# Gating in front of the low parts in three expert loops, and the first key units of an attention in two PSUM banks

## The chip, the cores and the metric

One core of one Trainium2 chip runs the whole program. The metric is the device time in microseconds of one launch, the median of several; lower is better. TensorE multiplies, ScalarE (ACT), VectorE (DVE) and GpSimd (POOL) do the elementwise work, SyncE (SP) issues nearly all transfers. Each engine has its own queue of instructions, which it works through in order, and waits at semaphores that the others raise.

## The reference

Four blocks of a gated cross-attention network on x of 4 x 256 tokens with 256 features. Each block is an attention and then a feed-forward step:

```python
x = x + tanh(g_xattn[i]) * xattn_i(layernorm(x), ...)
x = x + tanh(g_ffn[i])   * ffn_i(layernorm(x), ...)
```

The change touches three of the four feed-forward steps (blocks 0, 1 and 3), which are mixtures of experts, and the attention of block 1. An expert step is, for the routing weights `comb` of each token and expert:

```python
g = einsum('th,efh->tef', h, gate_w)
u = einsum('th,efh->tef', h, up_w)
a = silu(g) * u
routed = einsum('tef,te,ehf->th', a, comb, down_w)
```

Block 0 has 16 experts of width 128 and one shared expert, block 1 has 8 of width 512, block 3 has 16 of width 176 and a shared one of 352. The attention of block 1 has 16 heads of 128 features and no mask; its queries and keys are normalised per head:

```python
q, k, v = split_heads(h @ Wq), split_heads(ctx @ Wk), split_heads(ctx @ Wv)
q, k = rmsnorm(q, gq), rmsnorm(k, gk)
attn = softmax(q @ k.T * scale)
return (attn @ v) @ Wo
```

## The kernel before

**Number format.** A float32 product is made of three products of float32r parts: a value is split into a high part (an ACT copy that rounds) and a low part (value minus high part, on DVE or POOL), and `mm3` (L76 to L80) runs high x high (L78), low x high (L79) and high x low (L80). Splitting is most of what ACT, DVE and POOL do.

**Expert loops** (`ffn_phase`, L372). The expert features lie in blocks of 128: 17 blocks in block 0 of the network (tag f0), 32 in block 1 (f1), 25 in block 3 (f3). A *unit* is one block times one half of the tokens (512); `order` (L398) lists them: three blocks for both halves first, then both halves of each block, and where another phase follows, the last six blocks for half 0 and then for half 1. For unit n:

- TensorE: `project(n)` makes the gate product in PSUM bank 4 and the up product in bank 5 (12 matmuls of 512 columns). The gate product must find `silu_ready` of unit n-1, the up product must find `gated_ready` of unit n-1 (L550), since each has one bank. Then `add_y(m)` adds the down product of an older unit (6 matmuls).
- ACT: `gate_of` (silu), `split(b)` (the high part of a weight block that comes four units later, so in every second unit), `high(m)`.
- DVE: `low(m)`, `gate_up(n)` (silu x up, reading PSUM), `weigh(m)` (times the routing weights), for several units at once.
- POOL: `split(b)`, the low part of the weight block, right behind ACT's.

`done(n)` (L407) says which older units a step takes: none up to step 5, then two per step in steps 7 and 8, and from step 9 on `low` takes unit n-2, `weigh` unit n-1 and `add_y` unit n-3.

The DVE loop (L750 to L782) is, in its order: the centring (`early.centre`) and the epsilon (`early.eps`) of the *next* phase's norm of half 0, `low`, `gate_up`, then the norm of half 1 of *this* phase (`second`), routing, `weigh`. The early norm takes part in steps half_end[0]+4 to +8: TensorE means, DVE centre, ACT squares, TensorE variances, DVE epsilon, POOL inverse root, TensorE rows, DVE scale. In f0 (34 units, `half_end[0]` = 27) DVE centres in step 32; f1 has the same picture in steps 62 and 63. f3 has no following phase.

**The attention of block 1** (`xattn_phase` with tag x1, `normed` and `begun`, so that half 0 of its norm is already there). Keys are made in 32 units of 4 heads x 128 keys: `key_unit` (TensorE, product in bank 6), `copy_unit` (ACT copy to SBUF), `square_unit` (POOL), `sum_unit` (DVE), `reciprocal_unit` and `norm_unit` (POOL), `turn_unit` (TensorE transposes, into bank 6 again), `high_keys` (ACT), `low_keys` (DVE, which frees bank 6). Units 0 and 1 must be done before the first scores; unit 2 is begun in the opening and turned in the first step of the loop of heads. Beside them the opening does half 1 of the norm (`second`), the first projections of queries, and the first three blocks of weights (`prepare_vo`, `high_left`, `low_left`, `high_vo`, `low_vo`). Each engine has its order written out by hand: TensorE L1048 to L1062, ACT L1178 to L1193, DVE L1323 to L1342, POOL L1443 to L1456. Bank 2 belongs to the scores of even heads, which do not begin before the opening is over.

Of the kernel before, what the change touches and what calls it, by code (L numbers as in the profile page):

```python
# [70 lines left out]
def f32(ap):  # L71

    return ap.bitcast(F32)
# [298 lines left out]
def ffn_phase(k, tag, kind, widths, shared, blocks, gate, weights, router, bias, begun, following):  # L372
# [115 lines left out]
    with nc.Block() as block:  # L488
# [219 lines left out]
        def _(dve):  # L708
# [41 lines left out]
            for n in range(units + 2):  # L750
                if following and n == half_end[0] + 5:
                    early.centre(dve, k)
# [5 lines left out]
                if n < units:  # L758
                    gate_up(n)
# [45 lines left out]
def xattn_phase(k, tag, normed, gate, weights, key_weights, gq, gk, begun):  # L805
# [73 lines left out]
    k_ps = k.bank[6].rearrange("p (h n) -> p h n", h=4)  # L879
# [5 lines left out]
    def vo_ps(p):  # L885

        n = 7 if not normed else 0 if p >= EARLY else 4 + p % 2
        return k.bank[n].rearrange("p (h n) -> p h n", h=2)

# [5 lines left out]
    with nc.Block() as block:  # L895
# [17 lines left out]
        def _(pe):  # L913
# [23 lines left out]
            def key_unit(u):  # L937
# [4 lines left out]
                need(pe, k_copied, u)  # L942
                need(pe, keys_lo_ready, 2 if u == 2 else u - 1)
                tile = (2 * b + t) * P
                pe.matmul(k.bank[6], k.ctx32[:, tile:tile + P], wk[:, g * 4 * HD:(g + 1) * 4 * HD], start=True,
                          stop=True).then_inc(k_made, 1)

            def turn_unit(u):
                pe.wait_ge(k_normed, u + 1)
                pe.wait_ge(k_copied, 2 if u < 2 else min(units, u + 2))  # L950
                need(pe, keys_lo_ready, u)
                for h in range(4):
                    last = pe.transpose(k_ps[:, h, :], k_n[:, h, :], k.ident[:, :])
# [94 lines left out]
            if begun:  # L1048
                second.means(pe, k)
                key_unit(0)  # L1050
                second.variances(pe, k)
                project(0)
                key_unit(1)
                second.rows(pe, k)
                prepare_vo(0)
                turn_unit(0)
                project(1)
                stats(0)
                prepare_vo(1)
                turn_unit(1)  # L1060
# [52 lines left out]
        def _(act):  # L1113
# [14 lines left out]
            def copy_unit(u):  # L1128
                act.wait_ge(k_made, u + 1)
                need(act, k_normed, u - 1)  # L1130
                act.activation(k_sb[u % 2][:, :, :], k_ps, ACT.Copy).then_inc(k_copied, 1)

            def high_keys(u):
# [5 lines left out]
                act.activation(keys_t[0][:, 4 * g:4 * g + 4, t * P:(t + 1) * P], k_ps, ACT.Copy, scale=gains[:, 0:1])\  # L1139
# [38 lines left out]
            if begun:  # L1178
                second.squares(act)
                copy_unit(0)  # L1180
                high_left(0)
                high_left(1)
                copy_q(0)
                copy_unit(1)
                high_left(2)
                second.high(act, k)
                high_vo(0)
                high_keys(0)
                copy_q(1)
                high_vo(1)  # L1190
                high_keys(1)
# [36 lines left out]
        def _(dve):  # L1228
# [19 lines left out]
            def low_keys(u):  # L1248
# [3 lines left out]
                dve.scalar_tensor_tensor(keys_t[1][:, out[0], out[1]], k_ps, gains[:, 0:1],  # L1252
# [70 lines left out]
            if begun:  # L1323
# [3 lines left out]
                    .then_inc(gains_ready, 1)  # L1327
                sum_unit(0)
                second.eps(dve)
                low_q(0)  # L1330
                sum_unit(1)
                second.scale(dve)
# [1670 lines left out]
```

## Time and profile before

| | us |
|---|---|
| median of 3 runs | 1965.73 |
| lowest, highest | 1954.64, 1968.82 |
| the profiled execution | 1954.06 |
| its span, first to last instruction | 1952.1 |

In the span f0 lies at about 100 to 297 us, the attention of block 1 at 297 to 625, f1 at 625 to 942, and f3 at 1687 to 1952. The expert loops proper run from about 117, 630 and 1690 us. Times in the rows are us from the span's start; PE is the matmuls of TensorE, PEld its weight loads, which run just ahead of them. `[idle before <-releaser]` is how long an engine had nothing to do before the instruction and what ended that.

### The profile page before, as it was taken

The numbers are of one execution on the slowest core, as the hardware profiler recorded it, in microseconds if no ns is written. First come the engines' busy times: TensorE is split into PE (matmuls) and PEld (weight loads), VectorE is DVE, ScalarE is ACT, GpSimd is POOL, SyncE is SP. The second block draws the span as 40 slices with busy tenths as digits, with TensorE's granted clock in tenths as the row PEclk, the third lists the DMA queues.
The fourth block names the chain that finished last, engine by engine and source line by source line (L and its number), as shares of the span: only waits on it lengthen the run. The fifth ranks groups of instructions, "written<-read, shape, count | busy, mean of one in ns | idle before, by whom it ended". The sixth has DMA issues, their size and how long they took to land. (4 is left out here: it accounts for less than half of the span.)

```text
span 1952.1 us, 28425 instructions
## 1 busy us (share of the span) xinstructions
PE 1721.3 (88%) x9695; PEld 1390.7 (71%) x9708; DVE 1264.1 (65%) x2417; ACT 818.5 (42%) x1727; POOL 367.3 (19%) x318
## 2 busy tenths in 40 slices
PE   4379997999998999999778777799979999879998
PEld 3257775899998777777544445588869999757776
DVE  4644655888885455565566534888868888555554
ACT  1223324777765333332135442333236666423332
POOL 0012305554542121221210001022100000111120
PEclk7669998999998899999887677999989999989999
DMA  2013303000000112120100001011030000133330
GB/s 81 1 42 125 135 1 129 3 2 2 1 2 31 55 51 71 51 79 1 52 2 5 4 4 54 9 33 33 8 114 17 2 2 2 42 88 107 101 116 22
DMA packets 26587, 81.83 MB, mean 42 GB/s; under 512 B 4906, under 2 KB 5802, under 8 KB 25684
## 3 DMA queue, kind: packets, MB, share of 16 engines
q1 hardware_dynamic: 25732, 78.90, 12.4%
q8 instruction: 79, 1.29, 0.3%
q10 hardware_dynamic: 720, 1.18, 0.2%
q14 instruction: 56, 0.46, 0.1%
HBM read 78.58 MB, written 1.48 MB: 41 GB/s over the span
## 5 line engine op out<-in xcount | busy, mean ns | idle before, releaser
L736 DVE TENSOR_TENSOR f_a_lo<-f_act,f_a_hi 128x512 fp32r<-128x512 f32 x142 | 169.3, 1195 | 248.2 <-ACT f_a_hi L642 248.1
L78 PE MATMUL psum<-h_hi,f_w_hi 128*128 128x512 f32 x592 | 249.7, 422 | 20.6 <-DVE f_gated L718 16.7
L633 ACT ACTIVATE f_silu<-psum 128x512 f32<-128x512 f32 x148 | 88.4, 598 | 405.2 <-PE psum L80 405.1
L79 PE MATMUL psum<-h_hi,f_w_lo 128*128 128x512 f32 x592 | 241.0, 407 | 0.0
L80 PE MATMUL psum<-h_lo,f_w_hi 128*128 128x512 f32 x592 | 240.2, 406 | 0.0
L692 POOL TENSOR_TENSOR f_w_lo<-f_raw,f_w_hi 128x768 fp32r<-128x768 f32 x74 | 136.6, 1849 | 476.6 <-ACT f_w_hi L627 476.6
L78 PEld LDWEIGHTS psum<-h_hi,f_w_hi 128*128 128x128 f32 x592 | 115.8, 196 | 71.7 <-DVE f_gated L718 39.3
L718 DVE TENSOR_TENSOR f_gated<-f_silu,psum 128x512 f32<-128x512 f32 x148 | 100.2, 678 | 60.6 <-PE psum L80 60.6
L80 PEld LDWEIGHTS psum<-h_lo,f_w_hi 128*128 128x128 f32 x592 | 115.8, 196 | 28.8
L79 PEld LDWEIGHTS psum<-h_hi,f_w_lo 128*128 128x128 f32 x592 | 116.0, 196 | 25.1 <-issue 0.5
L78 PE MATMUL psum<-f_a_hi,f_w_hi 128*128 128x512 f32 x296 | 118.2, 399 | 5.6 <-DVE f_a_lo L736 5.6
L79 PE MATMUL psum<-f_a_hi,f_w_lo 128*128 128x512 f32 x296 | 116.1, 392 | 0.0
L80 PE MATMUL psum<-f_a_lo,f_w_hi 128*128 128x512 f32 x296 | 116.0, 392 | 0.0
L2181 DVE TENSOR_REDUCE r_top<-psum 128x4 f32<-128x1024 f32 x64 | 75.4, 1219 | 47.5 <-PE psum L1934 47.1
L642 ACT ACTIVATE f_a_hi<-f_act 128x512 fp32r<-128x512 f32 x142 | 88.7, 626 | 31.2 <-DVE f_act L730 24.2
L2054 ACT ACTIVATE r_probs<-psum 128x1024 f32<-128x1024 f32 x64 | 65.0, 1023 | 84.6 <-PE psum L1958 84.6
L730 DVE TENSOR_TENSOR f_act<-f_gated,f_spread 128x512 f32<-128x512 f32 x142 | 96.2, 681 | 4.7 <-DMA f_spread<-f_stored_rows 4.7
L1320 DVE TENSOR_TENSOR x_pt_lo<-psum,x_pt_hi 128x512 fp32r<-128x512 f32 x128 | 87.4, 683 | 11.7 <-ACT x_pt_hi L1158 11.3
L78 PE MATMUL psum<-x_z_hi,x_vo_hi 128*128 128x256 f32 x256 | 83.6, 326 | 0.8 <-DVE x_z_lo L1258 0.6
L1171 ACT ACTIVATE x_probs<-psum,x_shift,x_rrms 128x256 f32<-128x256 f32 x128 | 71.5, 568 | 28.0 <-DVE x_shift L1297 28.0
L1158 ACT ACTIVATE x_pt_hi<-psum 128x512 fp32r<-128x512 f32 x128 | 76.8, 600 | 14.4 <-PE psum L990 8.0
L990 PE MATMUL psum<-ident,x_probs 128*128 128x128 f32 x512 | 79.5, 278 | 1.6 <-DVE x_probs L1311 1.2
(398 smaller groups left out, 4579.3 us busy)
## 6 DMA issues: line engine op xcount, KB each, us to landing
f_raw<-in_f_w SPq DMA_DIRECT2D x74, 384.0 KB, 3.1
f_spread<-f_stored_rows SPq DMA_DIRECT2D x31, 512.0 KB, 4.2
x_raw<-in_x_w SPq DMA_DIRECT2D x8, 768.0 KB, 4.4
l_raw<-in_l_w SPq DMA_DIRECT2D x14, 384.0 KB, 3.1
x_raw<-in_x_w SPq DMA_DIRECT2D x8, 640.0 KB, 4.5
f_spread<-f_stored_rows SPq DMA_DIRECT2D x4, 448.0 KB, 6.7
f_spread<-f_stored_rows SPq DMA_DIRECT2D x4, 384.0 KB, 4.4
f_spread<-f_stored_rows SPq DMA_DIRECT2D x4, 320.0 KB, 4.4
```

The source lines that it names most:

```text
L78: pe.matmul(out, w_hi, v_hi, start=first, stop=False)
L79: pe.matmul(out, w_lo, v_hi, start=False, stop=False)
L80: return pe.matmul(out, w_hi, v_lo, start=False, stop=last)
L633: act.activation(silu[j % 2][:, :], g_ps(j)[:, :], ACT.Silu).then_inc(silu_ready, 1)
L642: act.activation(a_hi[j % 3][:, :], (act32[j % 3] if weighted[j] else gated[j % RING])[:, :], ACT.Copy)\
L692: pool.tensor_tensor(w_lo[b % SLOTS][:, :], raw[b % RAWS][:, :], f32(w_hi[b % SLOTS][:, :]), ALU.subtract).then_inc(w_lo_ready, 1)
L718: dve.tensor_tensor(gated[j % RING][:, :], silu[j % 2][:, :], u_ps(j)[:, :], ALU.mult)\
L730: dve.tensor_tensor(act32[j % 3][:, :], gated[j % RING][:, :], spread[fill % FILLS][:, cols], ALU.mult)\
L736: dve.tensor_tensor(a_lo[j % 3][:, :], (act32[j % 3] if weighted[j] else gated[j % RING])[:, :], f32(a_hi[j % 3][:, :]), ALU.subtract).the ...
L990: last = pe.transpose(t_ps[:, kt, t * P:(t + 1) * P], probs[j % 3][:, t, kt * P:(kt + 1) * P], k.ident[:, :])
L1158: act.activation(pt_hi[j % 2][:, :, :], t_ps, ACT.Copy).then_inc(pt_hi_ready, 1)
L1320: dve.tensor_tensor(pt_lo[j % 2][:, :, :], t_ps, f32(pt_hi[j % 2][:, :, :]), ALU.subtract)\
```

## The change

In the DVE loop of all three expert phases `gate_up(n)` moves to the front of the step, ahead of `early.centre`, `early.eps` and `low`. In the opening of the attention of block 1 key unit 1 gets bank 2, so that it can be made and turned beside unit 0; on all four engines the work on the two key units is moved ahead of the later steps of half 1's norm (`rows`, `scale`, `high`, `low`, `roots`), and the low part of weight block 0 goes from POOL to DVE.

```diff
@@ ffn_phase, DVE @@
             for n in range(units + 2):
+                if n < units:
+                    gate_up(n)
                 if following and n == half_end[0] + 5:
                     early.centre(dve, k)
                 if following and n == half_end[0] + 6:
                     early.eps(dve)
                 if n != 5:
                     for m in range(done(n), done(n + 1)):
                         low(m)
-                if n < units:
-                    gate_up(n)
                 if begun and n == 0:
                     second.eps(dve)
@@ xattn_phase @@
-    k_ps = k.bank[6].rearrange("p (h n) -> p h n", h=4)
+    def kb(u):
+        return k.bank[2] if u == 1 else k.bank[6]
+    def k_ps(u):
+        return kb(u).rearrange("p (h n) -> p h n", h=4)
@@ key_unit and turn_unit, TensorE @@
-                need(pe, k_copied, u)
-                need(pe, keys_lo_ready, 2 if u == 2 else u - 1)
+                if u >= 2:
+                    pe.wait_ge(k_copied, u)
+                    pe.wait_ge(keys_lo_ready, u - 1)
...
-                pe.wait_ge(k_copied, 2 if u < 2 else min(units, u + 2))
-                need(pe, keys_lo_ready, u)
+                pe.wait_ge(k_copied, u + 1 if u < 2 else min(units, u + 2))
+                if u >= 2:
+                    pe.wait_ge(keys_lo_ready, u)
@@ opening, TensorE @@
                 key_unit(0)
+                key_unit(1)
                 second.variances(pe, k)
                 project(0)
-                key_unit(1)
-                second.rows(pe, k)
                 prepare_vo(0)
                 turn_unit(0)
+                prepare_vo(1)
+                turn_unit(1)
                 project(1)
                 stats(0)
-                prepare_vo(1)
-                turn_unit(1)
+                second.rows(pe, k)
                 key_unit(2)
                 prepare_vo(2)
@@ opening, ACT @@
                 copy_unit(0)
                 high_left(0)
+                copy_unit(1)
                 high_left(1)
                 copy_q(0)
-                copy_unit(1)
+                high_vo(0)
+                high_keys(0)
+                high_vo(1)
+                high_keys(1)
+                copy_q(1)
                 high_left(2)
                 second.high(act, k)
-                high_vo(0)
-                high_keys(0)
-                copy_q(1)
-                high_vo(1)
-                high_keys(1)
                 copy_unit(2)
                 high_vo(2)
@@ opening, DVE @@
+                dve.wait_ge(left_hi_ready, 1)
+                dve.tensor_tensor(left_lo[:, 0:2, :], raw[0][:, :, 0:D], f32(left_hi[:, 0:2, :]), ALU.subtract)\
+                    .then_inc(left_lo_ready, 1)
                 sum_unit(0)
-                second.eps(dve)
                 low_q(0)
                 sum_unit(1)
-                second.scale(dve)
+                second.eps(dve)
                 low_vo(0)
                 dve.wait_ge(gains_ready, 1)
                 low_keys(0)
-                second.low(dve, k)
-                low_q(1)
                 low_vo(1)
                 low_keys(1)
+                low_q(1)
                 copy_stats(0)
+                second.scale(dve)
                 low_vo(2)
+                second.low(dve, k)
                 sum_unit(2)
@@ opening, POOL @@
             square_unit(0)
-            low_left(0)
+            square_unit(1)
             reciprocal_unit(0)
-            second.roots(pool, k)
             norm_unit(0)
-            square_unit(1)
             reciprocal_unit(1)
             norm_unit(1)
             low_left(1)
+            second.roots(pool, k)
             low_left(2)
             square_unit(2)
```

## Rows read from the trace of the kernel before

**Rows 1.** The page: busy time of the engines; two DVE groups of section 5.

```profile
PE 1721.3 (88%) x9695; PEld 1390.7 (71%) x9708; DVE 1264.1 (65%) x2417; ACT 818.5 (42%) x1727; POOL 367.3 (19%) x318
...
L736 DVE TENSOR_TENSOR f_a_lo<-f_act,f_a_hi 128x512 fp32r<-128x512 f32 x142 | 169.3, 1195 | 248.2 <-ACT f_a_hi L642 248.1
...
L718 DVE TENSOR_TENSOR f_gated<-f_silu,psum 128x512 f32<-128x512 f32 x148 | 100.2, 678 | 60.6 <-PE psum L80 60.6
```

**Rows 2.** Busy time by stretch (us; then PEclk, DMA share, GB/s): f1's loop, x1's opening.

```profile
697.76:885.62 187.86, 181.31 (x756) 140.11 (x756) 107.77 (x127) 65.89 (x108) 42.55 (x23) 1.00 0.19 63
...
302.94:328.90 25.96, 18.84 (x81) 14.23 (x81) 12.41 (x22) 10.69 (x20) 14.54 (x14) 0.74 0.41 133
```

**Rows 3.** Waits, in total, times, longest: windows of f0, f1 and f3, in this order.

```profile
PEld psum L78 <- DVE f_gated L718: 6.2, 11, 0.7
...
PEld psum L78 <- DVE f_gated L718: 17.8, 26, 1.0
...
PEld psum L78 <- DVE f_gated L718: 15.3, 19, 1.9
```

**Rows 4.** Timeline (start, duration) of two units of f1, all engines.

```profile
760.38 0.50 PE L78 MATMUL psum<-h_hi,f_w_hi 128*128 128x512 f32 x1 [0.31 <-DVE f_gated L718]
...
765.84 0.39 PE L80 MATMUL psum<-h_lo,f_w_hi 128*128 128x512 f32 x1
...
766.28 1.85 POOL L692 TENSOR_TENSOR f_w_lo<-f_raw,f_w_hi 128x768 fp32r<-128x768 f32 x1 [7.10 <-ACT f_w_hi L627]
...
766.75 1.93 DVE L736 TENSOR_TENSOR f_a_lo<-f_act,f_a_hi 128x512 fp32r<-128x512 f32 x1 [3.24 <-ACT f_a_hi L642]
...
768.60 0.67 DVE L718 TENSOR_TENSOR f_gated<-f_silu,psum 128x512 f32<-128x512 f32 x1
768.62 0.39 PE L80 MATMUL psum<-h_lo,f_w_hi 128*128 128x512 f32 x1
...
769.33 0.50 PE L78 MATMUL psum<-h_hi,f_w_hi 128*128 128x512 f32 x1 [0.31 <-DVE f_gated L718]
```

**Rows 5.** Timeline of PEld, f0 behind its last weight split: six units apart.

```profile
250.90 0.19 PEld L80 LDWEIGHTS psum<-f_a_lo,f_w_hi 128*128 128x128 f32 x1
...
276.06 0.19 PEld L80 LDWEIGHTS psum<-f_a_lo,f_w_hi 128*128 128x128 f32 x1
```

**Rows 6.** Timeline of x1's opening: a DVE instruction with a PSUM input beside POOL.

```profile
315.54 2.50 POOL L1412 TENSOR_TENSOR x_left_lo<-x_raw,x_left_hi 128x512 fp32r<-128x512 f32 x2
...
316.12 0.69 DVE L1237 TENSOR_TENSOR x_vo_lo<-psum,x_vo_hi 128x512 fp32r<-128x512 f32 x1 [1.61 <-ACT x_vo_hi L1126]
```

**Rows 7.** Timelines of DVE, PE, ACT, PEld and POOL: end of f0.

```profile
279.13 1.22 DVE L243 TENSOR_TENSOR cen<-x,psum 128x1024 f32<-128x1024 f32 x1 [1.47 <-PE psum L238]
...
287.64 0.69 DVE L736 TENSOR_TENSOR f_a_lo<-f_act,f_a_hi 128x512 fp32r<-128x512 f32 x1 [2.49 <-ACT f_a_hi L642]
...
281.48 0.40 PE L80 MATMUL psum<-h_lo,f_w_hi 128*128 128x512 f32 x1
...
293.41 0.47 PE L78 MATMUL psum<-f_a_hi,f_w_hi 128*128 128x512 f32 x1 [0.71 <-DVE f_a_lo L736]
...
281.53 1.05 ACT L248 ACTIVATE sq<-cen 128x1024 f32<-128x1024 f32 x1
...
282.88 1.99 PEld L254 LDWEIGHTS psum<-mean_w,sq 128*128 128x128 f32 x16
...
285.23 1.01 POOL L264 TENSOR_TENSOR rstd<-var,minus_half 128x4 f32<-128x4 f32 x1 [41.46 <-DVE var L260]
```

**Rows 8.** Timelines of DVE and PE: x1's opening.

```profile
305.36 0.66 DVE L1326 SCALAR_TENSOR_TENSOR x_gains<-x_gain 128x1 f32<-128x1 f32 x1 [4.57 <-DMA x_gain<-in_x_gk]
...
317.67 1.09 PE L953 MATMUL psum<-ident,x_k_n 128*128 128x128 f32 x4 [3.22 <-DVE x_keys_t_lo L1252]
320.86 2.04 PE L945 MATMUL psum<-x_wk,ctx_raw 128*128 128x512 f32 x2 [2.10 <-DVE x_keys_t_lo L1252]
...
328.90 0.66 PE L953 MATMUL psum<-ident,x_k_n 128*128 128x128 f32 x4 [1.80 <-POOL x_k_n L1430]
```

More of the change, by code:

```diff
@@ L941, in key_unit @@
                     pe.wait_ge(wk_loaded, 16)
-                need(pe, k_copied, u)
-                need(pe, keys_lo_ready, 2 if u == 2 else u - 1)
+                if u >= 2:
+                    pe.wait_ge(k_copied, u)
+                    pe.wait_ge(keys_lo_ready, u - 1)
                 tile = (2 * b + t) * P
-                pe.matmul(k.bank[6], k.ctx32[:, tile:tile + P], wk[:, g * 4 * HD:(g + 1) * 4 * HD], start=True,
+                pe.matmul(kb(u), k.ctx32[:, tile:tile + P], wk[:, g * 4 * HD:(g + 1) * 4 * HD], start=True,
                           stop=True).then_inc(k_made, 1)
@@ L949, in turn_unit @@
                 pe.wait_ge(k_normed, u + 1)
-                pe.wait_ge(k_copied, 2 if u < 2 else min(units, u + 2))
-                need(pe, keys_lo_ready, u)
+                pe.wait_ge(k_copied, u + 1 if u < 2 else min(units, u + 2))
+                if u >= 2:
+                    pe.wait_ge(keys_lo_ready, u)
                 for h in range(4):
-                    last = pe.transpose(k_ps[:, h, :], k_n[:, h, :], k.ident[:, :])
+                    last = pe.transpose(k_ps(u)[:, h, :], k_n[:, h, :], k.ident[:, :])
                 last.then_inc(k_turned, 1)
@@ L1130, in copy_unit @@
                 need(act, k_normed, u - 1)
-                act.activation(k_sb[u % 2][:, :, :], k_ps, ACT.Copy).then_inc(k_copied, 1)
+                act.activation(k_sb[u % 2][:, :, :], k_ps(u), ACT.Copy).then_inc(k_copied, 1)
             def high_keys(u):
@@ L1138, in high_keys @@
                 need(act, scores_ready, HEADS * (b - 1) + 4 * g + 4 if b else 0)
-                act.activation(keys_t[0][:, 4 * g:4 * g + 4, t * P:(t + 1) * P], k_ps, ACT.Copy, scale=gains[:, 0:1])\
+                act.activation(keys_t[0][:, 4 * g:4 * g + 4, t * P:(t + 1) * P], k_ps(u), ACT.Copy, scale=gains[:, 0:1])\
                     .then_inc(keys_hi_ready, 1)
@@ L1251, in low_keys @@
                 out = slice(4 * g, 4 * g + 4), slice(t * P, (t + 1) * P)
-                dve.scalar_tensor_tensor(keys_t[1][:, out[0], out[1]], k_ps, gains[:, 0:1],
+                dve.scalar_tensor_tensor(keys_t[1][:, out[0], out[1]], k_ps(u), gains[:, 0:1],
                                          f32(keys_t[0][:, out[0], out[1]]), ALU.mult, ALU.subtract)\
```

## The prediction

> **What bounds the kernel now.** I read the page's busy line first: the matmuls are busy for 88% of the span, DVE for 65% [rows 1]. So the question for each touched stretch is whether TensorE waits there, and for whom. The busy time by stretch says that f1's loop is TensorE's: 181.31 of 187.86 us busy, at a granted clock of 1.00, while the opening of the attention has 18.84 of 25.96 us and a mean clock of 0.74 [rows 2]. The waits then name one thing in the loops: the weight load of an up product waits for `f_gated`, 6.2 us in f0, 17.8 in f1, 15.3 in f3, together 39.3 us in 56 waits [rows 3]. The timeline shows how one comes about [rows 4]. The up product of unit n ends at 765.84 + 0.39 = 766.23, and `gate_up(n)` could run then. But DVE has `low(n-2)` in front. It starts at 766.75 and takes 1.93 us, because POOL's subtraction for the weight block (766.28, 1.85 us) is running; it ends 0.55 us after POOL's. The gating starts at 768.60, and the next up product at 769.33, although the gate product before it issued its last matmul at 768.62 and the next one should have followed 0.23 us later, at 768.85. The mean of 1195 ns over the 142 low parts [rows 1] is the same thing seen from afar: a mixture of 0.69 us ones and 1.93 us ones.
>
> **What one wait costs.** Two units take 769.33 - 760.38 = 8.95 us with one weight split among them [rows 4]. Behind f0's last split six units take 276.06 - 250.90 = 25.16 us, so two take 8.39 [rows 5]. The loss is 0.56 us per pair. The load's idle time in such a wait is 0.74 us, so I take 0.18 off each wait to get from idle time to loss: 39.3 - 56 x 0.18 = 29.2 us. That is all there is to win in the loops from this wait.
>
> **Part 1, the gating in front.** In unit n the gating now starts at about 766.26 and ends 0.68 later, at 766.94, 1.9 us before the up product wants it. `low(n-2)` starts at 766.86 instead of 766.75 and still ends at about 768.68, since POOL's end decides. It is needed by `add_y(n-2)`, which comes after the gate and up products of the next unit: at 768.85 + 1.39 = 770.24. The slack is 1.6 us. `weigh(n-1)` now runs from 768.60, 0.6 us earlier than before. So nothing queued behind the gating becomes late, and the wait goes. In the units without a split `low` is 0.6 us later than now and has over 2 us of slack. What is not in the rows of f1 is whether a gating that runs *beside* POOL is slowed too: it does now, and did not before. The nearest row is a DVE subtraction of the same size with one input in PSUM, which started inside a 2.50 us stretch of POOL and took 0.69 us [rows 6]. The upper bound is the low part's 1.93 us: then the gating would end where the low part ends now, at 768.68, still 0.17 before it is wanted, and the low part at 769.3, 0.9 before it is wanted. Both ends give the 29.2 us.
>
> The Trainium skill (SBUF — State Buffer, section "Who interferes with whom") says that VectorE and GpSimd hold a shared port pair exclusively, whoever issues first, and that a `tensor_tensor` contends with GpSimd's reads when both its inputs are in SBUF. By that rule the gating, with one input in PSUM, is free, and the low part, with both in SBUF, is held in full; the sum would be 29.2 us as well. The 0.69 and 1.93 us of rows 6 and 4 agree. The rule would speak against the change if a DVE instruction with two SBUF inputs now came ahead of POOL's and held up the weights; `weigh` starts 2.3 us after POOL's in the new order, so it does not.
>
> **What Part 1 adds.** `gate_up` also goes ahead of `early.centre` and `early.eps`, and these feed three other engines. In f0, step 32, the centring ran at 279.13, long before the up product of that step ended at 281.48 + 0.40 = 281.88 [rows 7]. Now it waits: gating 281.91, centring 0.60 later, at 282.51, done at 283.73. ACT's squares, which ran at 281.53 for 1.05, end at 284.81. TensorE has the variances behind them: their loads began at 282.88 and cannot begin before 284.87, so TensorE stands for 2.0 us, and what follows it, unit 33 above all, is 2.0 us late [rows 7]. In step 33 the epsilon waits for that unit's gating, to about 290.5; POOL's root (1.01 us, 0.24 after the epsilon's start [rows 7]) ends at 291.75, and the rows stand for another 0.9 us. That wait doesn't add up with the last one: the end of the loop hangs on DVE. Counted from the end E of the last up product (287.87 now, 289.87 then), the chain is gating E + 0.03, epsilon E + 0.63, low E + 0.72, weigh E + 1.32, ACT's high part E + 2.03, low E + 2.70, weigh E + 3.30, scale E + 3.90, low E + 5.04, and the last down product at E + 5.78 = 295.65. Now it starts at 293.41, which is E + 5.54: today the first low part is at 287.64, in front of the gating [rows 7]. So f0 ends 2.2 us later, and f1, which has the same end, too. f3 has no early norm, only the chain of low and weigh behind the last gating, and loses some 0.25 us. Together 4.7 us. If the 2.0 us were hidden after all it is 0.7; if the rows' wait came on top, 6.5.
>
> **Part 2, the attention's opening.** Today key unit 1 waits for bank 6: TensorE stands 3.22 us before turning it (317.67) and 2.10 us before key unit 2 (320.86), both times for `low_keys`; the loop then waits for unit 2's turn at 328.90 [rows 8]. In the new order I laid out each engine's queue. Key units 0 and 1 follow each other from 302.94 to 305.75 at the low clock. DVE is at the gains at 305.36 as now; the moved low part of weight block 0 costs it 0.68 us, and it is in front of `sum_unit(0)`, but POOL's 1.27 us for the same work go, and the square of unit 1 (1.04) comes ahead of POOL's reciprocal of unit 0. So unit 0 is normed at 310.5, and unit 1 at 314.7. Turn 1 goes at 314.8, 2.9 us earlier than now; `low_keys(1)` ends at 317.4. Then half 1's norm, which was ahead, is on the way: root 315.9 to 316.9 behind POOL's `low_left(1)`, rows 317.5, scale 318.3 to 319.5, ACT's high part to 320.6, and behind it on ACT the copy of unit 2 (its product is there at 320.0), to 321.1. On DVE `low_vo(2)` and the norm's low part stand in front of `sum_unit(2)`: sum 323.8 to 324.7, POOL 324.8 to 326.9. Turn 2 goes at 326.9 instead of 328.90: 2.0 us won, not the 5.3 us of the two waits, because the norm of half 1 is late next. The first scores come 2.7 us earlier but the loop goes by turn 2. Bounds: nothing won, if the norm's low part collides with POOL (a 1.2 us instruction, held for a further 1.0), to 3.5 us, if TensorE's clock rises earlier in the opening (0.74 on the mean now [rows 2]).
>
> **Sum.** -29.2 + 4.7 - 2.0 = -26.5 us. The profiled execution took 1954.06 us, just below the lowest run shown; it would take 1927.6. The median of the runs shown is 1965.73, 11.7 above it, and the terms are stalls, which a slower run has as well. I forecast against the median: 1965.7 - 26.5 = 1939.2 us.
>
> **The rivals.**
> - *The loop's wait is another's.* If the gating is only the last of two that come together (the weight block's low part from POOL, say), the wait stays and only Part 1's cost and Part 2 are left: +4.7 - 2.0, 1968.4 us, no change. For it: POOL's subtraction is in every one of these pairs. Against it: that subtraction ends at 768.13, 0.5 us before the gating starts, and serves a block four units ahead [rows 4]. 10%.
> - *The wait moves to the early norm for more than I count, or half of the waits stay,* for instance because `low` grows late in the catch-up of steps 6 to 8, where two older units are taken per step. With 10 us less won: 1949. For it: the chain through DVE, ACT, TensorE, DVE, POOL and TensorE is new in its order. Against it: each link has a duration in the rows. 12%.
> - *Slower, through TensorE's clock.* The new stall of 2.0 us at the ends of f0 and f1, and other idle times in the opening, could bring the granted clock to its lower level, 1.2 of 2.4 GHz, and keep it there. Each microsecond of dense work then costs one more. It decides from 26.5 us of dense work at the lower level; with 50 us it is 1965.7 + 23.5 = 1989. For it: the opening's mean clock of 0.74 follows its waits. Against it: f1's loop with its 22 waits has 1.00 [rows 2]. 3%.
> - The rest, 75%, is the forecast.
>
> **How the numbers follow.** About 1%, 19.7 us, is what a measurement of this kernel can tell from no change. The forecast's own terms range from 29.2 - 6.5 + 0 = 22.7 to 29.2 - 0.7 + 3.5 = 32.0 us won; against the median that is 1934 to 1943. The runs of before spread from 1954.64 to 1968.82, and a median of three can fall at either end: 1928 at the lower, 1946 at the upper. With the second rival on one side and the best case from the lowest run on the other the range is 1924 to 1952; the first and the third rival, 13%, are left out. Faster by over 1% is the forecast and a part of the second rival, 79%; within 1% the first and the rest of the second, 17%; slower 4%.
>
> **What the profile after would show.** The wait of L78's load for `f_gated` falls from 39.3 us to under 2; two units of f1 take 8.39 us, with and without a split; L718 keeps 0.68 us though it now runs beside POOL, and the long low parts of 1.93 us shrink to about 1.8 but stay as many. At the ends of f0 and f1 the variances (L254) wait some 2.0 us for ACT's squares, which come right behind a later centring (L243). In the opening turn 1 comes some 3 us earlier after the phase's start, turn 2 some 2 us. I am wrong if the pairs keep 8.95 us, if L718 takes over 1 us often, or if another wait of about 0.5 us per pair appears, on `f_a_lo` above all.

## The result, and the profile after

The changed kernel takes 1945.46 us in the median of 7 runs (1930.56 to 1953.76); the kernel before, run beside it, 1965.73 in 7 runs (1954.64 to 1970.46). The ratio is 0.9886, with a 95% interval of 0.9841 to 0.9930: 1.1% faster. The profiled execution took 1930.56 us, its span is 1928.7 where it was 1952.1, and the mean granted clock is 0.918 in both. So the two profiles, 23.4 us apart, can be laid beside each other.

The page of the kernel after: the busy line, and the two DVE groups that answer to [rows 1].

```profile
PE 1708.5 (89%) x9695; PEld 1394.8 (72%) x9708; DVE 1254.2 (65%) x2418; ACT 814.5 (42%) x1727; POOL 367.6 (19%) x317
...
L718 DVE TENSOR_TENSOR f_gated<-f_silu,psum 128x512 f32<-128x512 f32 x148 | 101.6, 688 | 301.8 <-ACT f_silu L633 225.7
...
L736 DVE TENSOR_TENSOR f_a_lo<-f_act,f_a_hi 128x512 fp32r<-128x512 f32 x142 | 159.2, 1124 | 4.4 <-ACT f_a_hi L642 4.3
```

The gating has the same length (688 ns, 678 before), the low parts are a little shorter (1124 ns, 1195 before), and the low part's 248 us of idle time ahead are now the gating's: DVE waits in front of the first instruction of its step, whichever that is. That DVE is idle as long as before says nothing of the gain.

The busy time by stretch of the kernel after, for the two windows of [rows 2] (columns: PE, PEld, DVE, ACT, POOL busy, PEclk, DMA share, GB/s):

```profile
302.94:325.72 22.78, 18.25 (x80) 14.24 (x80) 11.03 (x23) 12.78 (x26) 13.41 (x14) 0.75 0.45 148
697.76:885.62 187.86, 187.86 (x808) 151.33 (x807) 110.05 (x135) 67.13 (x113) 43.22 (x24) 1.00 0.18 59
```

In f1's loop TensorE is now busy for 187.86 of 187.86 us, where it was 181.31. In the three loops' windows TensorE no longer waits for `f_gated` anywhere [rows 3]. The timeline of the kernel after, one unit with a weight split and the next load that answers to it two units on:

```profile
763.36 1.86 POOL L692 TENSOR_TENSOR f_w_lo<-f_raw,f_w_hi 128x768 fp32r<-128x768 f32 x1 [6.53 <-ACT f_w_hi L627]
...
763.41 0.69 DVE L718 TENSOR_TENSOR f_gated<-f_silu,psum 128x512 f32<-128x512 f32 x1 [2.30 <-ACT f_silu L633]
764.02 1.76 DVE L736 TENSOR_TENSOR f_a_lo<-f_act,f_a_hi 128x512 fp32r<-128x512 f32 x1
765.70 0.68 DVE L730 TENSOR_TENSOR f_act<-f_gated,f_spread 128x512 f32<-128x512 f32 x1
...
763.40 0.19 PEld L80 LDWEIGHTS psum<-f_a_lo,f_w_hi 128*128 128x128 f32 x1
...
771.78 0.19 PEld L80 LDWEIGHTS psum<-f_a_lo,f_w_hi 128*128 128x128 f32 x1
```

Against [rows 4], which shows an earlier pair of units: the gating starts 0.05 us behind POOL's subtraction and takes 0.69 us beside it; the low part is the one that is held, to 765.78, 0.56 us after POOL's end at 765.22. The two units take 771.78 - 763.40 = 8.38 us.

For all that follows each kernel's profile is divided at the same places. The *main* part of a loop runs from the first weight load of its first down product to that of the sixth-last unit's (in f3 the fifth-last's), the *end* from there to the last unit's; x1 runs from the start of the phase's norm to the start of f1's. "Touched" is the sum of these seven. "Untouched" is the stretch between f1 and f3, from the norm behind f1 to f3's, whose instructions are the same in every kernel here. e1 to e10 are the experiments described below. All in us:

| kernel | span | f0 main, end | f1 main, end | f3 main, end | x1 | touched | untouched |
|---|---|---|---|---|---|---|---|
| before | 1952.1 | 113.11, 17.79 | 247.77, 17.79 | 191.91, 9.76 | 328.45 | 926.6 | 745.0 |
| after | 1928.7 | 108.88, 21.65 | 234.67, 23.25 | 181.57, 10.07 | 326.70 | 906.8 | 745.2 |
| e1 loops only | 1940.0 | 108.89, 21.63 | 234.70, 21.66 | 182.82, 10.08 | 328.71 | 908.5 | 747.6 |
| e2 attention only | 1964.2 | 113.11, 17.79 | 247.80, 17.79 | 196.14, 9.76 | 325.59 | 928.0 | 754.8 |
| e3 norm first | 1936.7 | 108.89, 18.09 | 234.70, 18.09 | 181.63, 10.07 | 325.28 | 896.8 | 754.7 |
| e4 busy wait | 1943.7 | 108.89, 21.63 | 234.69, 20.08 | 182.62, 10.08 | 325.98 | 904.0 | 761.7 |
| e5 split behind high | 1923.0 | 108.89, 17.79 | 234.71, 17.79 | 181.63, 9.76 | 328.63 | 899.2 | 741.5 |
| e6 front where split | 1926.6 | 108.88, 17.78 | 234.67, 17.79 | 181.42, 9.76 | 325.58 | 895.9 | 748.0 |
| e7 front elsewhere | 1953.2 | 113.11, 21.65 | 247.71, 21.62 | 192.71, 10.06 | 322.90 | 929.8 | 741.7 |
| e8 both mended | 1927.0 | 108.88, 17.79 | 234.68, 17.79 | 181.63, 9.76 | 320.46 | 891.0 | 754.2 |
| e9 split behind, opening | 1931.3 | 108.89, 17.79 | 234.68, 17.79 | 181.62, 9.76 | 326.18 | 896.7 | 754.3 |
| e10 as e4, again | 1946.9 | 108.89, 21.64 | 234.69, 20.08 | 182.64, 10.08 | 326.36 | 904.4 | 761.8 |

The last column is the reason for reading stages here and not totals: a stretch that no kernel changes differs by up to 20 us from profile to profile, as much as the whole effect. It follows the granted clock. The stretch by PE (busy, PEclk, DMA share, GB/s) in the kernel before, in e5 and in e4:

```profile
942.47:1687.47 745.00, 656.86 (x4198) 0.90 0.07 22
```

```profile
926.28:1667.75 741.47, 652.43 (x4204) 0.91 0.07 22
```

```profile
928.59:1690.30 761.71, 674.30 (x4205) 0.87 0.07 22
```

It need not be chance from run to run alone: the one kernel that was profiled twice, as e4 and e10, took 761.7 and 761.8 us.

Before to after, the mains give -27.7 (f0 -4.2, f1 -13.1, f3 -10.3), the ends +9.6 (3.9, 5.5, 0.3), x1 -1.75, and the rest of the program -3.6: -27.7 + 9.6 - 1.75 - 3.6 = -23.4. In the rest, the head of f1 (from its norm to its first down product) gives -4.1 and the head of f3 -1.2; other pieces give some of it back. What differs in the head of f1 is the clock. Eight microseconds of it at the same place, of the kernel before, then of the kernel after (PE busy, PEclk, DMA share, GB/s):

```profile
662.03:670.03 8.00, 8.00 (x19) 0.57 0.32 104
```

```profile
660.09:668.09 8.00, 7.93 (x34) 1.00 0.38 115
```

The loops' order does not matter there: e1, which has the new one, takes 46.67 us for this head, the kernel before 46.62. In the three profiles with the old opening of the attention (before, e1, e5) the head takes 46.6 to 46.9 us, in the nine with a new one 42.6 to 46.7. Whether the opening shifts the clock there or this is chance is not shown, so the 4.1 us are counted neither for the change nor against it.

**The ends.** The timelines of PE, DVE and ACT of the kernel after, end of f0, to be laid beside [rows 7]:

```profile
280.89 1.95 PE L254 MATMUL psum<-mean_w,sq 128*128 128x1 f32 x16 [1.67 <-ACT sq L248]
282.70 0.48 PE L78 MATMUL psum<-h_hi,f_w_hi 128*128 128x512 f32 x1
...
283.52 0.63 PE L78 MATMUL psum<-h_hi,f_w_hi 128*128 128x512 f32 x1
...
289.66 0.65 PE L270 MATMUL psum<-ident,rstd 128*128 128x128 f32 x4 [0.99 <-POOL rstd L264]
...
277.93 0.69 DVE L718 TENSOR_TENSOR f_gated<-f_silu,psum 128x512 f32<-128x512 f32 x1 [4.01 <-ACT f_silu L633]
278.54 1.21 DVE L243 TENSOR_TENSOR cen<-x,psum 128x1024 f32<-128x1024 f32 x1
...
279.78 1.06 ACT L248 ACTIVATE sq<-cen 128x1024 f32<-128x1024 f32 x1 [2.19 <-DVE cen L243]
```

Gating, centring, squares, variances: the chain is the one laid out, link by link, and TensorE stands 1.67 us (its loads 2.10). What was not foreseen is in the durations behind it: a matmul of 512 columns takes 0.63 us, where it took 0.40. The busy time by stretch of the kernel after (the end of f0, then of f1):

```profile
282.70:287.10 4.40, 4.40 (x14) 3.51 (x14) 0.00 (x0) 1.11 (x2) 0.00 (x0) 0.61 0.00 0
...
912.40:918.00 5.60, 5.60 (x17) 4.63 (x17) 0.00 (x0) 1.12 (x2) 0.00 (x0) 0.50 0.00 0
```

and the same place in the kernel before:

```profile
284.90:289.30 4.40, 4.40 (x21) 3.54 (x21) 1.82 (x4) 1.12 (x2) 1.01 (x1) 1.00 0.00 0
```

TensorE is busy throughout in all three, but at 0.61 it gets 14 matmuls done in the 4.40 us in which it did 21, and at 0.50 17 in 5.60 us. That is (1 - 0.61) x 4.4 = 1.7 us at f0 and (1 - 0.50) x 5.6 = 2.8 at f1, beside the wait.

**The opening of the attention**, timelines of PE, DVE and PE of the kernel after:

```profile
314.56 0.66 PE L961 MATMUL psum<-ident,x_k_n 128*128 128x128 f32 x4 [0.15 <-POOL x_k_n L1441]
316.77 0.65 PE L270 MATMUL psum<-ident,rstd 128*128 128x128 f32 x4 [0.50 <-POOL rstd L264]
...
321.45 1.22 DVE L286 TENSOR_TENSOR h_lo<-cen,h_hi 128x1024 fp32r<-128x1024 f32 x1
322.59 0.67 DVE L1251 TENSOR_REDUCE x_k_sum<-x_k_sq 128x4 f32<-128x512 f32 x1
...
325.72 1.12 PE L961 MATMUL psum<-ident,x_k_n 128*128 128x128 f32 x4 [3.88 <-POOL x_k_n L1441]
327.99 0.78 PE L78 MATMUL psum<-h_hi,x_left_hi 128*128 128x256 f32 x1
```

Turn 1 comes at 314.56 (317.67 before), turn 2 at 325.72 (328.90), with a wait of 3.88 us ahead of it that was 1.80 [rows 8]. The sum of unit 2 stands right behind the norm's low part, as laid out. Behind the wait the first matmul of 256 columns takes 0.78 us, where it took 0.47: the clock fell here too. It did so in all seven profiles in which this wait is 3.9 us (after, e2, e3, e4, e6, e7, e10), and in none of the three in which it is 1.4 to 1.8 us (before, e1, e5).

### The profile page after: what moved, and what is told of

Read it like the earlier page. It is cut to its first block and busy times, and to the rows that moved or that the text cites. A ratio compares the mean times of both kernels' runs of the same rounds, so it can differ in the third digit from the quotient of the medians.

```text
span 1928.7 us, 28425 instructions
## 1 busy us (share of the span) xinstructions
PE 1708.5 (89%) x9695; PEld 1394.8 (72%) x9708; DVE 1254.2 (65%) x2418; ACT 814.5 (42%) x1727; POOL 367.6 (19%) x317
## 5 line engine op out<-in xcount | busy, mean ns | idle before, releaser
L718 DVE TENSOR_TENSOR f_gated<-f_silu,psum 128x512 f32<-128x512 f32 x148 | 101.6, 688 | 301.8 <-ACT f_silu L633 225.7
L78 PE MATMUL psum<-h_hi,f_w_hi 128*128 128x512 f32 x592 | 244.8, 414 | 2.6 <-DVE h_lo L198 2.6
L736 DVE TENSOR_TENSOR f_a_lo<-f_act,f_a_hi 128x512 fp32r<-128x512 f32 x142 | 159.2, 1124 | 4.4 <-ACT f_a_hi L642 4.3
L730 DVE TENSOR_TENSOR f_act<-f_gated,f_spread 128x512 f32<-128x512 f32 x142 | 96.4, 683 | 5.8 <-DMA f_spread<-f_stored_rows 5.8
```

Source lines behind the costliest of these rows:

```text
L78: pe.matmul(out, w_hi, v_hi, start=first, stop=False)
L718: dve.tensor_tensor(gated[j % RING][:, :], silu[j % 2][:, :], u_ps(j)[:, :], ALU.mult)\
L730: dve.tensor_tensor(act32[j % 3][:, :], gated[j % RING][:, :], spread[fill % FILLS][:, cols], ALU.mult)\
L736: dve.tensor_tensor(a_lo[j % 3][:, :], (act32[j % 3] if weighted[j] else gated[j % RING])[:, :], f32(a_hi[j % 3][:, :]), ALU.subtract).the ...
```

## The experiments

**Each half of the change alone.** e1 is the kernel before with only this:

```diff
             for n in range(units + 2):
+                if n < units:
+                    gate_up(n)
...
-                if n < units:
-                    gate_up(n)
```

> The kernel before with the first part alone: gating in front in the three expert loops, the attention's opening as it was. My theory: the loops give what they gave in the changed kernel, f1 from its first down product to the one before its end 247.8 -> 234.7 us, f0 113.1 -> 108.9, and the ends of f0 and f1 lose 4 to 5.5 us each (17.8 us before from the fifth-last unit's down product to the last one's, 21.7 and 23.3 in the changed kernel). Span about 1952.1 - 21.6 = 1930.5 us, the attention at 328.5 us as before. Rival, that the opening feeds a better phase of clock or queues into the loops: the loops gain less than 10 us of f1's 13.

Measured: 1942.84 us median against 1964.66, ratio 0.9896 (0.9849 to 0.9942). The mains give 247.77 - 234.70 = 13.1 in f1, 4.2 in f0, 9.1 in f3, the ends +3.84 and +3.87. The loops' order is nearly all of the change. The span of 1940.0 us is 9.5 above the one forecast, and none of that lies in the touched stretches: the forecast had counted in the -3.6 of the rest of the program, which did not repeat.

e2 is the kernel after with the loops' DVE order of before.

> The changed kernel with the loops' order as before: the attention's opening alone. My theory: the attention's phase takes 326.7 us as in the changed kernel instead of 328.5, units of f0, f1 and f3 take 8.95 us per pair, the ends of f0 and f1 17.8 us; span about 1950.3 us. Rival, that the attention's gain is chance of the clock: 328 to 329 us.

Measured, in one run: the ends and the mains of f0 and f1 are those of before to 0.03 us, x1 takes 325.59 us, 2.9 less. f3's main took 4.2 us longer than before with the same instructions: in its first units the up product waits 2.96 us for the gating, where before it waited 1.50, and the clock fell there as well. The span, 1964.2 us against the forecast of 1950.3, lies higher by that and by 9.8 us in the untouched stretch. In f0 and f1 the two halves of the change do not touch each other.

**Is it the centring that is late at the ends?** e3 is the kernel after with the two instructions of the next norm in front again:

```diff
-                if n < units:
-                    gate_up(n)
                 if following and n == half_end[0] + 5:
                     early.centre(dve, k)
                 if following and n == half_end[0] + 6:
                     early.eps(dve)
+                if n < units:
+                    gate_up(n)
```

> The changed kernel with the next norm's centring and epsilon ahead of the gating again; gating still ahead of low. My theory (the ends lose because the centring waits for an up product, and because TensorE's clock falls in the wait that this makes): the variances find the squares ready, no wait of 2.1 us, no matmuls at the lower clock behind it, and the ends of f0 and f1 take 17.8 + 0.3 us instead of 21.7 and 23.3; span some 8.5 us below the changed kernel's 1928.7, about 1920. Rival (the ends lose because low and weigh stand behind the last gatings): the ends keep 3 us or more of their loss.

Measured: 1932.06 us against 1964.66, ratio 0.9833 (0.9789 to 0.9877). Both ends are 18.09 us, 0.30 over before. DVE's timeline and the busy time by stretch of e3, end of f0:

```profile
277.66 1.22 DVE L243 TENSOR_TENSOR cen<-x,psum 128x1024 f32<-128x1024 f32 x1 [1.16 <-PE psum L238]
280.50 0.69 DVE L718 TENSOR_TENSOR f_gated<-f_silu,psum 128x512 f32<-128x512 f32 x1 [1.62 <-PE psum L80]
```

```profile
283.40:287.80 4.40, 4.40 (x21) 3.54 (x21) 1.48 (x4) 1.12 (x2) 1.01 (x1) 1.00 0.00 0
```

The centring is done 1.6 us before the gating starts, the variances wait for nothing, and the clock stays at 1.00. So both parts of the ends' loss, the wait and the fall of the clock, come from the place of these two instructions. The 0.30 is the chain of low and weigh behind the last gating, forecast at 0.24 and 0.25. The forecast of the span, 1920, was missed by 16.7 us (1936.7), of which 9.5 lie in the untouched stretch.

**Does the clock fall because TensorE stands?** e4 fills the wait, and e10 is the same kernel again:

```diff
+                    for _ in range(7):
+                        pe.matmul(k.bank[7], k.zeros[:, 0:P], k.zeros[:, :], start=True, stop=True)
                     early.variances(pe, k)
```

> The changed kernel with seven matmuls of zeros (128 x 512, bf16, into bank 7, which nobody reads there; the result is unchanged) on TensorE in front of the early variances, where it waits 1.7 us for ACT's squares. It tells apart the two parts of the ends' loss. If the granted clock falls because TensorE stands there, it now stays at full: the up and gate products behind the variances take 0.23 us each and not 0.43, and the ends of f0 and f1 take 17.8 + 2.3 = 20.1 us instead of 21.7 and 23.3. If the fall has another cause (the one-column matmuls of the variances alone, say), the products stay slow and the ends stay at 21.7 and 23.3 or longer.

> The changed kernel with seven products of zeros ahead of the norm's variances, a second time, with nothing else altered and no output changed. The first time the granted clock fell behind the filled wait at the end of f0 (end 21.6 us) and held at the end of f1 (20.1 us). If an unfilled wait is all that brings the clock down and the first fall was chance, both ends take 20.1 us (17.8 + 2.3). If the filler changes nothing, both show a clock of about 0.5 to 0.6 for some 4 to 6 us and take 21.6 us or more. If it depends on where the filled wait falls in the sequence of work, f0 falls again and f1 holds again.

The timeline of e10 (PE, then PEld) at the end of f0, and its busy time by stretch behind the filled waits of f0 and of f1:

```profile
279.58 1.46 PE L618 MATMUL psum<-zeros 128*128 128x512 bf16 x6
...
281.18 1.86 PEld L254 LDWEIGHTS psum<-mean_w,sq 128*128 128x128 f32 x16 [0.64 <-ACT sq L248]
```

```profile
283.10:287.30 4.20, 4.20 (x13) 3.29 (x13) 0.00 (x0) 1.12 (x2) 0.00 (x0) 0.59 0.00 0
...
915.60:920.00 4.40, 4.29 (x19) 3.15 (x18) 1.40 (x4) 1.12 (x2) 0.56 (x1) 1.00 0.01 2
```

Both times the clock fell at the end of f0 (21.63, 21.64 us) and held at the end of f1 (20.08, 20.08). Where it held, the end is 17.79 + 2.29, which is the wait's and the chain's price as forecast (2.24). Where it fell, another 1.6 us came on top. With the wait unfilled it fell in 6 of 6 ends (after, e1, e7: 21.62 to 23.25), and in the 14 ends without the wait (before, e2, e3, e5, e6, e8, e9) it never did: they take 17.78 to 18.09. So the late centring brings the fall. That TensorE's standing is what does it fits f1, where filling the wait held the clock, and is not shown for f0, where the same filling did not; why is open. The second profile repeats the first to 0.01 us, so chance from run to run is an unlikely answer.

Nor does every wait of this length bring the clock down. In the untouched stretch, in the attention of block 3, TensorE stands for 2.56 us in all twelve profiles. The clock fell behind it in four (e3, e4, e8, e10) and stayed at 1.00 in eight. The wait in the kernel after, and the busy time by stretch of PE behind it, in the kernel after and in e3:

```profile
1448.92 0.35 PE L78 MATMUL psum<-h_hi,x_left_hi 128*128 128x256 f32 x1 [2.56 <-DVE x_q_lo L1280]
```

```profile
1448.90:1455.90 7.00, 6.78 (x53) 1.00 0.36 116
```

```profile
1452.00:1459.00 7.00, 7.00 (x43) 0.76 0.19 35
```

**Which steps does the gain come from?** e6 puts the gating in front only in the steps in which a weight block is split, e7 only in the others:

```diff
+            splits = [split_at(b) for b in range(3, blocks)]
             for n in range(units + 2):
-                if n < units:
+                first = n < units and n in splits
+                if first:
                     gate_up(n)
...
+                if n < units and not first:
+                    gate_up(n)
```

with `n not in splits` in e7.

> The changed kernel with the gating in front only in steps in which a weight block is split, and where it was before in the others. My theory: f1's main part 234.7 us, f0's 108.9, the ends of f0 and f1 17.8 us (no splits there), f3's 9.8 instead of 10.1. Rival (the order pays in every step): main parts between 234.7 and 247.8.

> The opposite: the gating in front only in steps without a split, where it was before in the steps with one. My theory: nothing of the loops' gain (f1's main part 247.8 us, f0's 113.1, 8.95 us per pair) and all of the ends' loss (21.6 to 23.3 us instead of 17.8). Rival as above: half of the gain or more.

Measured, in one run each: e6 has all of the gain (234.67 in f1, as after) and none of the loss (17.78 and 17.79); e7 has none of the gain (247.71) and all of the loss (21.65 and 21.62). When the last six blocks come to their second half no weights are left to split, so the steps of the early norm are among e7's.

**Is POOL the cause of the wait?** e5 leaves DVE's order as it was before the change and turns ScalarE's, so that POOL's subtraction comes later:

```diff
+                for m in range(done(n), done(n + 1)):
+                    high(m)
                 for b in range(3, blocks):
                     if split_at(b) == n:
                         split(b)
-                for m in range(done(n), done(n + 1)):
-                    high(m)
```

> The kernel before, DVE's order untouched, with ACT's split of a weight block behind its high parts of the step instead of in front. It tests the cause of the loop's wait without moving the gating. My theory (low is late because ACT's split comes first and POOL's subtraction then holds it): POOL's subtraction starts some 0.6 us later, low runs in 0.69 us in front of it, the gating ends in time, two units take 8.39 us, f1's main part takes 234.7 us as in the changed kernel instead of 247.8, f0's 108.9 instead of 113.1, and the ends stay at 17.8 us, since the norm's centring is where it was; span about 1952 - 13 - 4 - 10 = 1925 us. Rival (the gating is late because it stands behind any low at all): 8.95 us per pair and 247.8 us as before.

Measured: 1924.59 us against 1961.35, ratio 0.9832 (0.9787 to 0.9877). The timelines of e5 (ACT, POOL, DVE), the same step of f1 as in the lines of the kernel after:

```profile
765.37 0.62 ACT L642 ACTIVATE f_a_hi<-f_act 128x512 fp32r<-128x512 f32 x1
765.89 0.84 ACT L627 ACTIVATE f_w_hi<-f_raw 128x768 fp32r<-128x768 f32 x1
...
766.81 1.84 POOL L692 TENSOR_TENSOR f_w_lo<-f_raw,f_w_hi 128x768 fp32r<-128x768 f32 x1 [6.54 <-ACT f_w_hi L627]
...
766.03 0.69 DVE L736 TENSOR_TENSOR f_a_lo<-f_act,f_a_hi 128x512 fp32r<-128x512 f32 x1 [2.30 <-ACT f_a_hi L642]
766.64 0.68 DVE L718 TENSOR_TENSOR f_gated<-f_silu,psum 128x512 f32<-128x512 f32 x1
767.24 1.97 DVE L730 TENSOR_TENSOR f_act<-f_gated,f_spread 128x512 f32<-128x512 f32 x1
```

The low part is done before POOL starts, and the gating, still behind it, runs in time. In the kernel before, POOL's subtraction started 0.05 us behind the end of the up product (766.28 against 766.23 [rows 4]); here it is some 0.5 us later. Now `weigh` (L730, both inputs in SBUF) is the one that is held, 1.97 us, to 769.21, 0.56 after POOL's end at 768.65; and it has time. The mains are those of after to 0.06 us, the ends those of before. That shows the cause: in the kernel before, the gating was late because the low part in front of it was held by POOL. The Trainium skill (SBUF — State Buffer, section "Who interferes with whom") says that a `tensor_tensor` contends with GpSimd's reads when both its inputs are in SBUF. The rows agree on both sides: L736 and L730 are held to 0.55 or 0.56 us past POOL's end, L718, with one input in PSUM, keeps 0.68 to 0.69 us beside it.

**The opening of the attention.** e8 is e6 with three moves more, each of which takes key unit 2 past the norm or the weights:

```diff
+                copy_unit(2)
                 high_left(2)
                 second.high(act, k)
-                copy_unit(2)
@@ opening, DVE @@
+                sum_unit(2)
                 low_vo(2)
                 second.low(dve, k)
-                sum_unit(2)
@@ opening, POOL @@
+            square_unit(2)
             low_left(2)
-            square_unit(2)
```

> The kernel of the run before the last (in front where split), and in the attention's opening key unit 2 ahead of half 1's norm as well: on ACT its copy ahead of high_left(2) and the norm's high part, on DVE its sum ahead of low_vo(2) and the norm's low part, on POOL its square ahead of low_left(2). My theory (with keys 0 and 1 in front the norm is late next, and holds the copy and the sum of unit 2): turn 2 comes about 2.7 us earlier than in the changed kernel, which had it 28.4 us after the phase's start, and TensorE's wait of 4.0 us before it falls to under 2; the attention's phase takes 323.5 us (325.2 to 326.7 in the runs with the changed opening). With the loops 234.7, 108.9 and 17.8 us the span is some 8 us below the changed kernel at the same clock. Rival (something else holds turn 2): turn 2 moves by less than 1 us.

> What two experiments did well, together: in the loops ScalarE's high part of the activation in front of the weight block's high part and VectorE's order as it was before the change (as in the split behind the high part); in the attention the new opening with the three moves (copy and sum of key unit 2, square of it on GpSimd) ahead of the norm's and the weights' steps. Nothing of the computation changes. If the two are independent, the loops are f0 108.9 and 17.8, f1 234.7 and 17.8, f3 181.6 and 9.8 us (main part, end), the attention's phase 320.5 to 323 us (328.5 before), and the total lies 29 + 5 to 8 = 34 to 37 us below the kernel before at the same granted clock: about 1927 where before is 1962. If the gain in the attention is lost again behind the loops (the head of f1's loop, which waits for transfers, eats it), the attention's phase is shorter but f1's first down product comes later after it, and the total is 29 us below. If the split behind the high part holds the opening up (the end of f0 hands its norm over earlier or later), turn 2 comes later than 26 us after the phase's start.

Measured: e8 1928.17 us against 1961.35, ratio 0.9845 (0.9808 to 0.9882); e9, which has e5's loops and e8's opening, 1931.57 against 1954.77, ratio 0.9861 (0.9818 to 0.9905). That is 23.2 us less, where the sum of the two had been forecast at 34 to 37: the loops came as forecast, x1 did not. The span of e8, 1927.0, is 1.7 us below that of the kernel after and not some 8; its untouched stretch is 9.0 us longer. Turn 2 of e8 and of e9, on PE:

```profile
319.42 0.66 PE L965 MATMUL psum<-ident,x_k_n 128*128 128x128 f32 x4 [3.29 <-POOL x_k_n L1445]
```

```profile
322.90 1.12 PE L961 MATMUL psum<-ident,x_k_n 128*128 128x128 f32 x4 [3.29 <-POOL x_k_n L1441]
```

The busy time of PE by stretch (PE, PEclk, DMA share, GB/s), the opening and the last part of x1 with what follows, of e8, then of e9:

```profile
303.00:313.00 10.00, 7.67 (x40) 0.83 0.48 145
...
588.00:623.00 35.00, 28.87 (x195) 0.93 0.14 46
```

```profile
305.00:315.00 10.00, 9.57 (x44) 0.62 0.34 102
...
590.00:625.00 35.00, 29.70 (x188) 0.83 0.06 18
```

Both have the same wait of 3.29 us ahead of turn 2, but e8 gets there 25.9 us after the phase's start and e9 27.5. TensorE's clock stood at 0.83 in one opening and at 0.62 in the other, which is the likely reason; that e5's loops hold the opening up, for which a turn 2 later than 26 us was named as the sign, these two profiles can't exclude. Towards the phase's end it is 0.93 against 0.83. Behind turn 2 the clock stayed at 1.00 in e8 and fell in e9. x1 takes 320.46 and 326.18 us: 5.7 us between the same instructions. With such a spread what the three moves give (1.0 us at turn 2 between e6, 26.9, and e8; nothing between e6's 325.58 and e9's 326.18 in x1) can't be settled by one profile each. The forecast that the wait would fall under 2 us was wrong: it is 3.29 where it was 3.9.

No version is shown to be better than e5, a swap of two ScalarE statements with nothing else changed: its ratio of 0.9832 has an interval that overlaps those of e3, e8 and e9, and also that of the change itself (up to 0.9877 against from 0.9841). That e5 is better than the change rests on the stages, the ends above all.

## Why the prediction was right, and where a size was off

The direction, the place and the price of the loops' wait were forecast as they came. Two sizes were off, the ends' and f3's, both by the clock.

**The wait and its price: right.** 0.56 us per pair, 39.3 us of idle time worth 29.2. By loop the same working gives f0 6.2 - 11 x 0.18 = 4.2, f1 17.8 - 26 x 0.18 = 13.1, f3 15.3 - 19 x 0.18 = 11.9. Measured: 4.23, 13.10 and 10.34. f0 and f1 are exact.

**f3: 1.6 us too much.** The one long wait of 1.9 us in f3 was counted as won but for 0.18. It stood in the first unit, whose time from down product to down product went from 5.81 to 5.55 us only. DVE's wait for the routing weights' transfer and TensorE's behind it, in the kernel after (timelines of DVE and PE, then the busy time by stretch):

```profile
1725.99 0.69 DVE L730 TENSOR_TENSOR f_act<-f_gated,f_spread 128x512 f32<-128x512 f32 x1 [5.76 <-DMA f_spread<-f_stored_rows]
...
1727.43 0.77 PE L78 MATMUL psum<-f_a_hi,f_w_hi 128*128 128x512 f32 x1 [4.32 <-DVE f_a_lo L736]
```

```profile
1727.00:1731.00 4.00, 3.57 (x9) 2.89 (x10) 3.47 (x4) 1.88 (x3) 1.82 (x1) 0.57 1.02 285
```

TensorE stood 4.32 us, where the kernel before stood 3.28, and the clock was 0.57 behind it: (1 - 0.57) x 3.57 = 1.5 us. The wait went, and a fall of the clock took its place. That the change brings this fall is not shown. It comes behind a wait for a transfer, and of the twelve profiles only that of the kernel before has none there; e2, with the order of before in f3, has one too. e5, e6 and e8 have the same 181.4 to 181.6 us of main; e1, e4 and e10, where the clock stayed down for longer, have 1.1 to 1.3 more.

**The gating beside POOL: right.** 0.69 us, the lower of the two bounds. The low part ends 0.56 us after POOL, as it did.

**The ends: the chain right, the price half.** The term was +4.7: 2.24 each in f0 and f1, 0.25 in f3. Measured +3.86, +5.46 and +0.31, together +9.6, outside the bound of 6.5. The step that failed is "TensorE stands for 2.0 us, and what follows it is 2.0 us late": it prices a wait by its length alone. e4 and e10 give the length's part, 2.29, where the clock held; the rest, 1.6 in f0 and 3.2 in f1 (5.46 - 2.29), is the clock. The rival "slower through TensorE's clock" named the cause of this and had the wrong size for it: it asked for 26.5 us of dense work at the lower level, each costing one more, and 1.6 + 3.2 = 4.8 us lost are some 5 us of such work. The prediction took f1's loop, with 1.00 in spite of 22 waits, as evidence against it; those waits are of some 0.7 us, and the one that counts here is of 2.1.

**The rows' wait: right that it does not add up.** It is 0.99 us on PE, forecast 0.9, and the end with the clock up is 2.29 over before.

**The attention: place right, worth 1.75 for 2.0, and that by luck, as two errors cancel.** Turn 1 came 2.9 us earlier after the phase's start and turn 2 3.0 us (28.3 for 31.3), not 2.0; the norm's low part kept its 1.22 us, so the collision with POOL that was the lower bound did not occur. But the clock fell behind the wait of 3.9 us ahead of turn 2, to 0.79 from 327 to 337 us, where the kernel before had 1.00. By the phase's end 1.2 of the 3.0 were gone; the clock is the likely reason, and no run separates it. The other profiles with this opening have x1 at 322.9 to 326.4, so 2.1 to 5.5 us below before; those with the old opening (before, e1, e5) have 328.5 to 328.7. So the opening does win something, and its size scatters by more than the 2.0 us forecast.

**The sum.** -27.7 + 9.6 - 1.75 = -19.8 in the touched stretches against -26.5; the rest of the program, for which nothing was forecast, made it -23.4 between the profiles, and the medians differ by 20.3. That the profiles' difference comes nearer to the forecast than the touched stretches' is luck. The forecast of 1939.2 is 6.3 us below the measured median, which is about the ends' 4.9 and f3's 1.6.

## What to carry to other kernels

Where an engine's queue serves two customers, look at which of its instructions is held by another engine and put the one that someone waits for in front of it; but move it past the held instruction alone. Here the gating had to pass only `low`, and only in the steps with a split; passing the next norm's centring cost a third of the gain. Better still, ask what does the holding: one swap on ScalarE moved POOL's subtraction by 0.5 us to where the instruction that it holds has time, and kept the whole gain of the loops with nothing lost at the ends. And when an edit puts a wait of some 2 us into a stretch that ran at full clock, do not price it by its length alone: here such a wait cost 3.9 to 5.5 us at the ends, and elsewhere in the same kernels a wait of 2.56 us cost nothing beside its length in eight profiles of twelve.

## What the runs showed of the hardware

- Behind a wait of TensorE of 2.1 us (its loads'; 1.7 on PE), followed by the 16 one-column matmuls, the granted clock fell to its lower level (1.2 of 2.4 GHz) in 6 of 6 ends, at a cost of 1.6 to 3.2 us each. The same one-column matmuls without the wait left it at 1.00 in 14 of 14. The waits of some 0.7 us of f1's loop left it at 1.00 (181.31 of 187.86 us busy), and a wait of 2.56 us in the attention of block 3 left it there in 8 profiles of 12.
- With seven products of zeros in that wait the clock held in one place and not in the other, both times alike.
- A low part of 128x512 with both inputs in SBUF took 0.69 us alone (e5), and 1.93 us (before) and 1.76 us (after) when it started behind POOL's subtraction, ending 0.55 or 0.56 us after it. With one input in PSUM the same size took 0.68 to 0.69 us beside POOL.
- The time of a run follows its mean granted clock: the changed kernel took 1930.56 us at 0.918, 1935.44 at 0.911, 1945.46 at 0.904 and 1953.76 at 0.900. Identical instructions between f1 and f3 took 741.5 us at 0.91 (e5), 745.0 at 0.90 (before) and 761.7 at 0.87 (e4). What sets the clock from run to run and from kernel to kernel stays open, and a change of 1% has to be seen against it.
